# Where the routing work of two mixture-of-experts layers runs: both feed-forward fronts inside the attention stream, rows normalised on VectorE

### Which function is being tuned?

```python
def _layernorm(x, axis=-1, eps=1e-05):
    m = jnp.mean(x, axis=axis, keepdims=True)
    v = jnp.var(x, axis=axis, keepdims=True)
    return (x - m) / jnp.sqrt(v + eps)
...
        # _L0_ffn_ref: each expert takes at most `capacity` tokens of each choice
        xf = x.reshape(tokens, hs)
        scores = jax.nn.softmax(xf @ router_w, axis=-1)
        expert_weights, top_experts = jax.lax.top_k(scores, TOP_K)
        out = jnp.zeros_like(xf)
        for k in range(TOP_K):
            y = _dispatch_compute(xf, top_experts[:, k].astype(jnp.int32), w1, w2, capacity)
            out = out + y * expert_weights[:, k][:, None]
...
        # _L1_ffn_ref: every expert is computed for every token, then weighted
        shared = jax.nn.silu(X @ sW1 + sb1) @ sW2 + sb2
        logits = jnp.einsum('btd,ed->bte', X, routing_W) + expert_bias
        activation = jnp.sqrt(jax.nn.softplus(logits))
        top_vals, top_idx = jax.lax.top_k(activation, K)
        combine = jnp.sum(jax.nn.one_hot(top_idx, E, dtype=X.dtype) * top_vals[..., None], axis=-2)
...
    x = x + _L0_attn_ref(_layernorm(x, axis=-1), ...)
    x = x + _L0_xattn_ref(_layernorm(x, axis=-1), ctx_1024, ctx_1024, mask_1x1xSxS2_bk1, ...)
    x = x + _L0_ffn_ref(_layernorm(x, axis=-1), ...)
    x = x + _L1_attn_ref(_layernorm(x, axis=-1), ...)
    x = x + _L1_xattn_ref(ctx_1024, ctx_1024, _layernorm(x, axis=-1), ...)
    x = x + _L1_ffn_ref(_layernorm(x, axis=-1), ...)
    return x
```

### Which lines change?

Layer 0's front moves into the first stream. For six batches VectorE normalises the rows some 44 slots after the batch's cross-attention begins, TensorE transposes and routes them at 47 and 49, and the choice is made in three groups of batches (0 to 3, 4 and 5, 6 and 7) in place of two halves; the root of the rows is taken in four groups of two batches, with one more small operation each. The first group is chosen and placed within the stream and GpSimd starts six of its scatters there; ten more of that group, then eight of each later group, follow after the stream. The last two batches, the two last choices and their positions come in the stream's last slots, when no head is left. The first expert's weights are loaded before, the second's after the scatters.

In the second stream VectorE in place of GpSimd normalises the rows, and it does so for four batches in place of GpSimd's eight; the four others are normalised by ScalarE (scale and a shifted mean) and are transposed and routed within the expert matmuls of batch 1. Their expert weights follow during batches 2 and 3.

```diff
+        CHOICE = ((0, 4), (4, 6), (6, 8))
...
-        GROUPS = ((0, 1), (1, B), (0, B // 2), (B // 2, B), (0, 4), (4, 6), (6, 8))
-        ROOTS = {0: (2, 3), 2: (4, 5, 6)}
+        GROUPS = ((0, 1), (1, B), (0, B // 2), (B // 2, B), (0, 2), (2, 4), (4, 6), (6, 8), (0, 2), (2, 4), (4, 8))
+        GROUP_NORM = (0, 0, 1, 1, 2, 2, 2, 2, 5, 5, 5)
+        FROM = {0: 0, 1: 0, 2: B, 5: 2 * B}
+        ROOTS = {0: (2, 3, 4, 5, 6, 7), 2: (8, 9, 10)}
-        NROOT = 4 + 9
+        NROOT = 4 + 9 + 1
...
-        FRONT = (79, 95, 111)
-        ROUTED = ((0, TJ * 6), (TJ * 6, NT))
+        ROUTED = ((0, TJ * 4), (TJ * 4, NT))
...
-        def normalise_rows(pool, b):
...
-            for j in range(TJ):
-                nc.gpsimd.tensor_scalar(xf[b % 2][:, j, :], X[:, b * TJ + j, :], mv[:, b * TJ + j, 0:1],
-                                        rstd[:, b * TJ + j:b * TJ + j + 1], ALU.subtract, ALU.mult).then_inc(f_xn, 1)
...
+        TOKENS = {0: (B * H, 6), 2: (0, 4)}
+        ROOTED = ((5, 5, 6, 6, 7, 7, 8, 8), (9, 9, 10, 10, 11, 11, 11, 11))
+        def rows_of(k, t):
+            return xf[t // TJ % 2][:, t % TJ, :] if k else tok(t)[:, 0:D]
+        def normalise_rows(act, k, b):
+            act.wait_ge(s_gr, NROOT * ROOTED[k][b])
+            if k:
+                wait_past(act, t_T, B + b - 1)
...
+            for t in range(TJ * b, TJ * b + TJ):
+                nc.scalar.activation(rows_of(k, t), X[:, t, :], ACT.Identity, bias=shifted_mean[:, t:t + 1],
+                                     scale=rstd[:, t:t + 1]).then_inc(t_n, 1)
+        def normalise_rows_dve(dve, k, b):
+            if k:
+                wait_past(dve, t_T, B + b - 1)
...
+            for t in range(TJ * b, TJ * b + TJ):
+                nc.vector.tensor_scalar(rows_of(k, t), X[:, t, :], mv[:, t, 0:1], rstd[:, t:t + 1], ALU.subtract, ALU.mult).then_inc(t_n, 1)
...
+        def row_transposes(pe, k, b, to):
+            pe.wait_ge(t_n, NT * k + TJ * (b + 1))
             for m in range(DH):
                 for j in range(TJ):
...
+                    last = nc.tensor.transpose(to[:, m * S + j * P:m * S + (j + 1) * P], rows_of(k, TJ * b + j)[:, m * P:(m + 1) * P], ident[:])
+            last.then_inc(t_T, 1)
...
+        def keep_rows_transposed(act, k, b, frm):
+            act.wait_ge(t_T, B * k + b + 1)
+            if not k:
+                wait_past(act, s_lg, b - 1)
+            nc.scalar.copy(xT_all[:, :, b * S:(b + 1) * S] if k else xr[:, b % 2], frm[:].rearrange("p (k s) -> p k s", k=DH)).then_inc(t_k, 1)
+        def router_logits(pe, k, b, to):
+            pe.wait_ge(t_k, B * k + b + 1)
+            for j in range(TJ):
+                for m in range(DH):
+                    rows = xT_all[:, m, b * S + j * P:b * S + (j + 1) * P] if k else xr[:, b % 2, m, j * P:(j + 1) * P]
+                    last = nc.tensor.matmul(to[:, j * E:(j + 1) * E], rows, (f_router if k else router)[:, m, :],
+                                            start=m == 0, stop=m == DH - 1)
             last.then_inc(s_lg, 1)
...
+        def copy_logits(dve, k, b, frm, count=1):
+            dve.wait_ge(s_lg, B * k + b + count)
+            nc.vector.tensor_copy(logits[:, TJ * b:TJ * (b + count), :],
+                                  frm[:, 0:TJ * E * count].rearrange("p (j e) -> p j e", e=E)).then_inc(s_lgc, count)
...
+        def choose(dve, u, part):
+            lo, hi = (TJ * b for b in CHOICE[u])
+            shape, wide = [P, hi - lo, E], [P, hi - lo, E, E]
+            v, b_, t_ = score[:, lo:hi], beats[:, 0:hi - lo], ties[:, 0:hi - lo]
+            if part == 0:
+                dve.wait_ge(s_lgc, CHOICE[u][1])
+                step(dve, nc.vector.reduce_max(top[:, lo:hi], logits[:, lo:hi], AX.X))
+                nc.vector.tensor_tensor(logits[:, lo:hi], logits[:, lo:hi], top[:, lo:hi].unsqueeze(2).broadcast_to(shape), ALU.subtract).then_inc(s_ctr, 1)
+            if part == 1:
+                dve.wait_ge(s_re, u + 1)
+                step(dve, nc.vector.reduce_sum(top[:, lo:hi], expv[:, lo:hi], AX.X))
+                step(dve, nc.vector.reciprocal(top[:, lo:hi], top[:, lo:hi]))
+                step(dve, nc.vector.tensor_tensor(v, expv[:, lo:hi], top[:, lo:hi].unsqueeze(2).broadcast_to(shape), ALU.mult))
+            if part == 2:
+                step(dve, nc.vector.tensor_tensor(b_, v.unsqueeze(2).broadcast_to(wide), v.unsqueeze(3).broadcast_to(wide), ALU.is_gt))
+                step(dve, nc.vector.tensor_tensor(t_, v.unsqueeze(2).broadcast_to(wide), v.unsqueeze(3).broadcast_to(wide), ALU.is_equal))
+            if part == 3:
+                step(dve, nc.vector.tensor_tensor(t_, t_, lower[:].unsqueeze(1).broadcast_to(wide), ALU.mult))
+                step(dve, nc.vector.tensor_tensor(b_, b_, t_, ALU.add))
+            if part == 4:
+                step(dve, nc.vector.reduce_sum(rank[:, lo:hi], b_, AX.X))
+                for c in range(TOPK):
+                    nc.vector.tensor_scalar(chosen[u][:, c], rank[:, lo:hi], float(c), None, ALU.is_equal).then_inc(s_ch, 1)
+                dve.wait_ge(s_ch, TOPK * (u + 1))
...
+        def exp_of_choice(act, u):
+            lo, hi = (TJ * b for b in CHOICE[u])
+            act.wait_ge(s_ctr, u + 1)
+            nc.scalar.activation(expv[:, lo:hi], logits[:, lo:hi], ACT.Exp).then_inc(s_re, 1)
+        def count_choice(pe, u, to):
+            n_ = TOPK * TJ * (CHOICE[u][1] - CHOICE[u][0]) * E
+            pe.wait_ge(s_ch, TOPK * (u + 1))
+            flat = chosen[u][:].rearrange("p c t e -> p (c t e)")
+            nc.tensor.matmul(to[:, 0:n_], earlier[:], flat, start=True, stop=True)
+            nc.tensor.matmul(to[:, n_:2 * n_], ones[:], flat, start=True, stop=True).then_inc(s_pp, 1)
+        def copy_counts(dve, u, frm):
+            n_ = TOPK * TJ * (CHOICE[u][1] - CHOICE[u][0]) * E
+            dve.wait_ge(s_pp, u + 1)
+            nc.vector.tensor_copy(prefix[u][:].rearrange("p c t e -> p (c t e)"), frm[:, 0:n_]).then_inc(s_cc, 1)
+            nc.vector.tensor_copy(total[u][:].rearrange("p c t e -> p (c t e)"), frm[:, n_:2 * n_]).then_inc(s_cc, 1)
+            dve.wait_ge(s_cc, 2 * (u + 1))
+        def place(dve, u, part):
+            lo, hi = (TJ * b for b in CHOICE[u])
+            n_ = hi - lo
+            ch, bf, tt, wide, pk = chosen[u], before[u], total[u], [P, TOPK, n_, E], pick[:, :, 0:n_, :]
+            sl, ov = slot[:, :, lo:hi], over[:, :, lo:hi]
+            if part == 0:
+                if u == 0:
+                    step(dve, nc.vector.memset(bf[:, :, 0, :], 0.0))
+                else:
+                    step(dve, nc.vector.tensor_copy(bf[:, :, 0, :], run[:]))
+                for t in range(1, n_):
+                    step(dve, nc.vector.tensor_tensor(bf[:, :, t, :], bf[:, :, t - 1, :], tt[:, :, t - 1, :], ALU.add))
+                if u < len(CHOICE) - 1:
+                    step(dve, nc.vector.tensor_tensor(run[:], bf[:, :, n_ - 1, :], tt[:, :, n_ - 1, :], ALU.add))
+            if part == 1:
+                step(dve, nc.vector.tensor_tensor(bf[:], bf[:], prefix[u][:], ALU.add))
+                step(dve, nc.vector.tensor_tensor(pk, bf[:], ch[:], ALU.mult))
+                step(dve, nc.vector.reduce_sum(sl, pk, AX.X))
+                step(dve, nc.vector.tensor_tensor(pk, ch[:], row0[:].unsqueeze(2).broadcast_to(wide), ALU.mult))
+                step(dve, nc.vector.reduce_sum(first[:, :, lo:hi], pk, AX.X))
+            if part == 2:
+                step(dve, nc.vector.tensor_scalar(ov, sl, float(CAP), 65536.0, ALU.is_ge, ALU.mult))
+                step(dve, nc.vector.tensor_tensor(sl, sl, ov, ALU.add))
+                step(dve, nc.vector.tensor_tensor(sl, sl, first[:, :, lo:hi], ALU.add))
+                nc.vector.tensor_copy(row[:, :, lo:hi], sl).then_inc(s_row, 1)
+                step(dve, nc.vector.tensor_tensor(pk, ch[:], score[:, lo:hi].unsqueeze(1).broadcast_to(wide), ALU.mult))
+                step(dve, nc.vector.reduce_sum(weight[:, :, lo:hi], pk, AX.X))
...
+        def scatter(pool, t, c):
+            nc.gpsimd.indirect_dma_start(out=xe_rows[:, :], out_offset=bass.IndirectOffsetOnAxis(ap=row[:, c, t:t + 1], axis=0),
+                                         in_=tok(t), in_offset=None, bounds_check=TOPK * E * CAP - 1,
+                                         oob_is_err=False).then_inc(s_scat, 16)
...
+                rlink(nc.vector.scalar_tensor_tensor, shifted_mean[:, lo:hi], mv[:, lo:hi, 0], -1.0, r, ALU.mult, ALU.mult)
...
+                lo, count = TOKENS[first]
+                for b in range(count):
+                    if s == lo + H * b + 44:
+                        normalise_rows_dve(dve, first // 2, b)
+                    if s == lo + H * b + 50:
+                        copy_logits(dve, first // 2, b, bank[7])
+                if not first:
+                    z = s - B * H
+                    if z == 20:
+                        number_tokens(dve)
+                    for part, at_ in enumerate((99, 101, 102, 103, 109)):
```

(244 more changed lines are left out.)

221 lines of the change are left out of this document (43 added, 178 removed).

### What did one profiled run look like?

One profiled execution on the slowest core, in us unless ns is written; L12 is line 12 of the kernel. 1 busy time (PEld: TensorE's weight loads), 2 busy tenths in 40 slices (PEclk: granted clock), 3 DMA queues, 4 the chain that ended last, 5 costly groups with the idle time before them and its releaser, 6 DMA issues.

```text
span 1816.9 us, 31308 instructions
## 1 busy us (share of the span) xinstructions
PE 1597.8 (88%) x10409; PEld 1225.4 (67%) x10409; DVE 969.0 (53%) x3225; ACT 686.8 (38%) x1656; POOL 571.8 (31%) x798
## 2 busy tenths in 40 slices
PE   4898999998718999959999999999996788887899
PEld 3666665665515666648889898899885455555787
DVE  6888788787431000136534444444443477877444
ACT  2555555554301211203334333343342456443322
POOL 3665555555161011122011110120100465672100
PEclk8999999999758999969999999999997799988999
DMA  7443432234021332340000000000000332210000
GB/s 163 122 112 89 118 99 63 64 76 129 1 78 48 116 131 80 121 148 1 1 1 1 1 1 0 2 1 1 1 1 12 98 99 74 65 37 1 12 18 18
DMA packets 140177, 100.14 MB, mean 55 GB/s; under 512 B 21878, under 2 KB 133555, under 8 KB 139776
## 3 DMA queue, kind: packets, MB, share of 16 engines
q1 hardware_dynamic: 131888, 89.54, 17.7%
q0 software_dynamic: 3072, 7.45, 1.1%
q10 hardware_dynamic: 5072, 1.26, 0.6%
HBM read 42.11 MB, written 18.91 MB: 34 GB/s over the span
## 4 chain that ended last, share of the span: by engine, by line
PE 61%; issue 13%; POOL 10%; DVE 8%; ACT 4%; DMA 2%; SPq 1%; POOLq 0%; DVEq 0%; ACTq 0%
POOL psums L755 6%; PE bank L1492 6%; PE bank L1504 6%; PE bank L1842 4%; PE bank L1905 3%; PE bank L884 3%; PE bank L1937 3%; PE bank L503 3%; PE bank L493 3%; PE bank L1880 2%; PE bank L996 2%; PE bank L1858 2%; PE bank L930 2%; PE bank L1926 2%; PE bank L1935 2%
## 5 line engine op out<-in xcount | busy, mean ns | idle before, releaser
L755 POOL TENSOR_TENSOR psums<-arena 128x256 f32<-128x256 f32 x384 | 283.0, 744 | 261.2 <-ACT arena L1189 257.9
L1189 ACT ACTIVATE arena<-bank 128x512 f32<-128x512 f32 (+1 forms) x384 | 212.4, 562 | 292.4 <-PE bank L949 267.0
L1794 POOL TENSOR_TENSOR arena<-arena,ones 128x256 f32<-128x256 f32 x64 | 46.4, 725 | 452.6 <-ACT arena L2027 452.5
L930 PE MATMUL bank<-arena 96*128 96x256 bf16 (+1 forms) x768 | 145.8, 274 | 33.6 <-DMA arena<-k_part 14.6
L949 PE MATMUL bank<-arena 98*128 98x256 bf16 (+1 forms) x768 | 142.3, 267 | 3.6 <-ACT arena L1189 3.5
L930 PEld LDWEIGHTS bank<-arena 96*128 96x128 bf16 x768 | 57.9, 100 | 107.1 <-issue 30.5
L1842 PE MATMUL bank<-ctxs,arena 128*128 128x256 f32 (+1 forms) x512 | 120.8, 360 | 0.3 <-issue 0.2
L599 DVE CUSTOM_DVE_ANT_0 masked<-bank,kmask 128x256 bf16<-128x256 f32 x256 | 96.3, 419 | 37.0 <-PE bank L930 36.2
L1492 PE MATMUL bank<-oT,arena 128*128 128x512 f32 x256 | 113.3, 601 | 1.0 <-ACT oT L1522 1.0
L1504 PE MATMUL bank<-arena 128*128 128x256 f32 x512 | 112.6, 380 | 0.7 <-ACT arena L1529 0.7
L596 DVE TENSOR_REDUCE row_top<-bank 128x2 f32<-128x512 f32 x128 | 86.0, 685 | 44.4 <-PE bank L930 43.1
(11 more groups left out here) (337 smaller groups left out, 3538.2 us busy)
## 6 DMA issues: line engine op xcount, KB each, us to landing
arena<-k_part SPq DMA_DIRECT2D x288, 64.0 KB, 2.4
arena<-q_part SPq DMA_DIRECT2D x282, 64.0 KB, 2.4
arena<-in_L_ffn_w SPq DMA_DIRECT2D x16, 1024.0 KB, 8.1
xe_rows<-arena SPq DMA_DIRECT2D x16, 257.0 KB, 4.4
arena<-xe_rows SPq DMA_DIRECT2D x16, 257.0 KB, 8.7
out_rows<-arena SPq DMA_DIRECT2D x16, 256.0 KB, 4.2
ctxs<-in_ctx SPq DMA_DIRECT2D x16, 256.0 KB, 3.1
arena<-in_L_attn_w_kv SPq DMA_DIRECT2D x2, 1024.0 KB, 4.9
```

The costliest lines, as they stand in the source:

```text
L755: nc.gpsimd.tensor_tensor(psums[:, i % 8, :], probsT[:, i % 8, 0, :], probsT[:, i % 8, 1, :], ALU.add).then_inc(s_ps, 1)
L930: last = nc.tensor.matmul(bank[i % 2][:, j * cols:(j + 1) * cols], qS[0:STACK, g % 2, head_of(i), j * P:(j + 1) * P], kS[0:STACK, g % 2, h ...
L1189: nc.scalar.activation(to, frm, ACT.Exp).then_inc(s_ex, 1)
```

### What were the times without the change?

| | |
|---|---|
| time, median of 3 runs | 1815.05 us |
| the profiled execution: its time, its span | 1818.71 us, 1816.9 us |
| busy TensorE, VectorE, ScalarE, GpSimd | 88%, 53%, 38%, 31% of the span |
| chain that ended last, by engine | PE 61%, issue 13%, POOL 10%, DVE 8%, ACT 4%, DMA 2% |
| mean granted TensorE clock | 0.942 of full speed |

### What was expected?

Layer 0's front, where nothing else runs, was taken to hold 78 us on the path, mostly small VectorE operations and 32 GpSimd scatters in a row. 1815 - 44 + 15 - 8 = 1778 us, range 1758 to 1802 us.

### Did it help?

The kernel needs nearly the same time, 0.28% less.

The changed kernel takes 1812.43 us, the median of 20 runs (1803.3 to 1817.86), against 1815.14 us before in as many (1811.22 to 1826.84): ratio 0.9972, 95% interval 0.9958 to 0.9985. It is faster by 5 us of 1815 by the ratio and by 2.7 us by the medians; 37 us were forecast, and the time lies outside the range of 1758 to 1802 us.

The account below looks back on a forecast made before the run.

Parts of the forecast that it names:

- The front off the path: Layer 0, behind the first stream's last residual: 78 us become about 34, so 44 us come off the path.
- The earlier scatters fit beside that: Layer 0's front: scatters before the last eight run beside the last two batches' routing, about 17 us plus 2 us handing over.
- What the stream pays: First stream: 15 us back, from 9 us of TensorE work, 4 us of VectorE bursts and 2 us for six scatters.
- The rival that was named: First stream: VectorE paces it, its added work and TensorE's 9 us lengthen it, tail gives nothing: 1819 us; no separate chance.
- the 22 and 4 us added on VectorE: First stream: VectorE takes on 22 us for six batches and four more roots of about 4 us; most fits.
- The second stream and the tail: GpSimd is rid of eight batches' normalising at 2.42 us each, against four batches' routing and ScalarE's table changes: 8 us gained.

### Why was the prediction wrong?

The forecast was 1778 us: 44 us saved by taking most of layer 0's routing front, the work between its attention and its experts, off the path, 15 us paid for it in the first attention stream, and 8 us saved in the second stream and the tail. Measured were 1812.43 us, ratio 0.9972.

**The front off the path: right.** The forecast said that behind the last residual addition of the first stream some 34 us would stand in place of 78, up to TensorE's first work on the experts' rows: the last two batches' routing, 19 us, then eight scatters at 1.28 us each, their landing and the load. That stretch took 78.1 us before and 36.1 us after, 42.0 us less, with scatters every 1.27 us, 2.30 us of landing and 3.25 us of loading. The last two batches' places were ready 20 us after the residual. "The earlier scatters fit beside that" came true with nothing to spare: GpSimd stood 4.0 us until the places of the two batches before were written, then issued sixteen scatters in a row, and the ninth, the first of the last group, began 0.9 us after its own places were there.

**What the stream pays: the step that failed.** It was put at 15 us: 9 us of TensorE's own added work, 4 us of waits in VectorE's bursts, 2 us for six scatters on GpSimd. It was 38.9 us. The sum had no term for a hand-over and for what standing costs afterwards. Before each batch's router products, the small matmuls that score its tokens for the experts, TensorE's program waits until ScalarE has copied the batch's transposed rows out of PSUM. Two slots lie between transposes and products, but ScalarE's program had an exponential, a cast, the shift rows and a DMA issue ahead of that copy, so TensorE stood with nothing to do, up to 2.2 us a batch and 11.2 us in all over the six batches whose routing now lies in the stream. After a wait of 2.2 us it worked at a granted clock of 0.50 for 6.5 us, where it had been at 1.00: 6.40 us busy at half clock is 3.2 us of work at full, so there the slow stretch costs more than the wait. Four of the six batches had such a stretch, of 3.4 us once and 6.8 us three times. The trace of the kernel before showed one already: TensorE stood 2.16 us at 438 us, waiting for a DMA of shift rows, and then worked 3.4 us at a clock of 0.51. With nothing changed but that the copy stands one slot sooner in ScalarE's program, the kernel took 1790.57 us, 24 us less by the ratios (0.9839 against 0.9972) and 22 by the medians, 13.7 us of it in the first stream and 8.3 us in the second, which had the same hand-over. This hand-over, with the clock that it costs, is the main cause of the lost gain: some 24 of the 34 us by which the forecast missed.

The Trainium skill, "TensorE: Matmul & The Clock Gate", section "A second HAM failure mode: psum-queue depth-cycling", tells of a kernel in which short idle stretches between groups of matmuls make the clock swing between its two levels, and throughput fall though the single matmul at full clock is as fast as ever. The trace here agrees: in four of the six batches stretches at 1.00 and 0.50 alternate, with a stand of 2.2 us ahead of the slow one.

**The rest of the stream's price.** With the copy one slot sooner the stream still ended 25.2 us later than before the change. 10.6 us are the first four batches with a front (29.8, 29.0, 31.4 and 30.8 us in place of 27.6), where 6 of the 9 us forecast for TensorE's work belong. The first two of them, at a granted clock of 1.00, are 2.2 and 1.4 us longer, near the 1.5 us a batch of the forecast; the other two still have 3.4 us each at half clock. Another 14 us lie in the last two batches, where the first choice of experts, its places and the early scatters sit on VectorE and GpSimd. With these behind the stream the first of the two fell from 37.0 to 30.3 us, but the second rose from 21.0 to 27.7 us and the front grew by 8.8 us. 6 us had been set aside for such waits in the whole stream: this term was too small as well.

**The rival that was named pointed at the wrong engine.** It had VectorE pace the stream and every microsecond added there lengthen it, with 1819 us. Its sum does not follow from its own rows: the 22 and 4 us added on VectorE and the 9 us on TensorE make 35 us and not 48, which gives 1806 us. The time came close to 1819 us, but not for that reason: with ScalarE in place of VectorE normalising the rows, some 5 us less for VectorE there, the six batches of the first stream took 192.7 us against 193.0 us. In the fifth of the six, which holds the first choice of experts, work on VectorE did lengthen the stream.

**The second stream and the tail: the size was right by luck.** 8 us were forecast, 5.1 and 4.7 us were saved. But the second stream paid for the same late copy, where TensorE stood 9.7 us in all; with the copy one slot sooner it saved 13.4 us, so the gain was forecast too small and the hand-over hid it.

**A stage that the forecast left alone.** Experts and memory took 855.2 us against 844.9 us, with the same code there but for the counts that some waits ask for. The change put the memory stage's loop some 70 instructions further back in VectorE's program. VectorE then stood 5.9 us in all at the loop's two returns, with nothing that it waits for in the profile, where it had stood 0.6 us. In the 200 us around the returns eight packets of instructions moved on queue 14, where none had moved: one during each stand, one within 0.3 us behind it, and four elsewhere. The two batches behind the returns took 75.3 and 73.4 us in place of 70.8 each. With 46 one-element memsets ahead of the loop VectorE stood 0.5 us, no packet moved there, the two batches took 70.9 us each, the stage 845.2 us, and the kernel 1800.46 us (ratio 0.9902). Not every shift does it: with 12 instructions fewer ahead of the loop, when ScalarE normalises the rows, it still stood 5.7 us. That the place of the loop causes the standing is shown; that the time is spent fetching instructions is read from the packets. The two batches make 7.1 us of the stage's 10.3; the memsets brought the other 3 us back too, and why is open.

The Trainium skill, "Runtime: NRT & Kernel Launch", section "Instruction fetch mechanics", says that an engine holds a small window of its program, and that a taken branch to a place outside it has to wait for a DMA of that place. The packets during and right behind the two stands here, of 3.1 and 2.8 us, agree with it.

With both repaired, the copy one slot sooner and the memsets, the kernel took 1779.15 us (ratio 0.9785). The hand-over and the loop's place together are thus worth the 34 us by which the forecast missed. That this comes out at 1778 us is luck in part, as two errors cancel: in that kernel the first stream still pays 23.1 us, 8 more than forecast, and the second stream and the tail save 20.1 us, 12 more than forecast.

### What carries over to other kernels?

Work moved into a full pipeline is priced by its hand-overs, not by its busy time: for each one read, in the program order of the engine that hands over, what stands ahead of it, and place the copy before the next slot's work. A wait of 2.2 us on TensorE, in a stretch that ran at full clock, here brought up to 6.8 us of work at half clock, so look at the granted clock behind each new wait. If a stage whose code is unchanged gets longer at a loop's returns, look for an engine that waits for nothing and for instruction packets, and move the loop in its program before you look for a cause in the data.

### What did the runs show of the hardware?

Two things were not expected. A single stand of 2.2 us, in a stream where TensorE had been busy 26.5 of 27.6 us a batch before the change, was followed by 6.5 us at a granted clock of 0.50; with the copy one slot sooner, stands of 0.8 us were followed by no such stretch in two batches and by 3.4 us of it in two others. And the place of a loop in VectorE's program was worth up to 10 us in a stage of 845 us: the change moved the loop some 70 instructions back, and VectorE's standing at its two returns went from 0.6 to 5.9 us; the memsets moved it 46 further, and the standing went to 0.5 us.
